# A four-layer graph-attention kernel: the heavy rows of layer 0 gathered beside the last lists, and its nodes every third step of the scan

## The chip, the cores and the metric

The program runs on one core of a Trainium2 chip. The metric is the time of one execution on the device in microseconds (us). Three runs of the kernel before gave 2599.92, 2600.12 and 2603.57 us, median 2600.12 us.

## The reference

`x` is 8192 x 128, float32. `adj` is 8192 x 8192, int32, with entries 0 and 1; row i and column j are joined with a chance that falls as 1/sqrt((1+i)(1+j)), so the first rows and columns are far denser than the last. Four attention layers run one after the other on the same adjacency:

```python
h = jnp.maximum(_layernorm(x, axis=-1), 0.0)
x = x + _L0_gnn_ref(h, adj, L0_gnn_W, L0_gnn_a)
...
def _L0_gnn_ref(x, adj, W, a):
    h = x @ W
    s_src = h @ a_src
    s_dst = h @ a_dst
    e = leaky_relu(s_src[:, None] + s_dst[None, :], 0.2)
    e = where(adj > 0, e, NEG_INF)
    return softmax(e, axis=1) @ h
```

Layer 1 has another slope, layer 2 drops weights under 1e-4, scales and adds h and an elu, and layer 3 has four heads and an elu. The kernel uses that `adj` is sparse: for each row it works only on the columns that are joined to it.

## The kernel before

**Scan.** One loop of `STEPS` = 71 steps, unrolled on every engine, reads the whole adjacency (268 MB) once and turns it into lists of edges. The work is cut into 65 items: item 0 is the 8 heaviest rows ("hub") cut in pieces of columns, item 1 the rest of tile 0, and item i the 128 rows of tile i-1. SyncE (SP) loads an item in two halves of 2 MB into a ring of three half buffers (line 774). ScalarE (ACT) turns a half into flags (L1305). VectorE (DVE) finds the flagged places, eight runs of columns for an ordinary item (L1601), and picks and sorts them (L1547 to L1590). Three steps later GpSimd (POOL) packs the found places (`pack`, L929 to L932) and marks the first slot of every row (`mark_first_slots`, L941, L951); TensorE (PE) spreads the places into lists of 128 edges, "chunks" (`list_keys`, L1040); ACT keeps them (L1330), DVE writes the column numbers into `columns` (L1610), and one step later POOL, PE and ACT make two 0/1 matrices for every chunk (`turned_blocks` L961, L1068, L1339) that SP saves in DRAM (L781, L782). Tile 0 has 33 chunks, the hub unit: their lists are made in 17 pieces of up to two chunks, at steps 13, 16, ... 61. All 64 tiles have 321 chunks.

**Nodes of layer 0.** The scan also carries the layer norm and the product with W for the 8192 nodes, a quad of four tiles at a time, 16 quads: `node_stats` (DVE, L592, L597), `node_rstd` (ACT, L605, L607), `node_normal` (POOL, L615), `node_transpose` (PE, L625), `node_relu` (ACT), `node_product` (PE, L644), `node_copy` (ACT, L661), `node_add` and `node_split` (DVE, L653 to L696), `save_table` (SP, L786). A quad enters at every fourth step: statistics at the end of DVE's step 4k, normal and transposes in step 4k+2, ReLU and product in step 4k+3, copy and split in step 4k+4, the store of its 512 table rows in SP's step 4k+7. The last quad is split behind DVE's search in step 64. `mean_begin`, `mean_product`, `mean_keep` and `save_mean` follow the loop and write the mean row of the table.

**Test.** When all lists are made and saved, DVE puts together whether any list overflowed (L1642 to L1664) and sets `s_flag`; all engines read it and branch: sparse path if none did, dense path otherwise. Only the sparse path runs with these inputs.

**Layers.** In the sparse path POOL's program is nothing but indirect DMAs (L995): for every unit (the hub unit with 33 chunks, then 26 others with 6 to 16) and every chunk it gathers 128 rows of the layer's table into a ring in SBUF, 321 gathers a layer. The ring shares its memory with the scan's buffers: the hub rows of layer 0 lie where the first two half buffers of the adjacency were. PE, DVE and ACT work on a unit once its rows are in: scores (for the hub unit a maximum over groups of four chunks, L1110 and L1724), exponentials (L1408, L1409), weighting (L1836), sums (L1177). SP streams the 0/1 matrices of the coming units (L826, L829). A unit's place in the ring can be filled again once its sums are done (unit 5 waits for unit 0). A layer's gathers wait for all 17 stores of its table.

The order is written out by hand: every engine takes its instructions strictly in program order and waits at semaphores.

## Time and profile before

| | us |
|---|---|
| median of three runs | 2600.12 |
| the profiled execution | 2606.21 |
| its span | 2604.5 |
| POOL busy | 1641.8 (63%) |
| DVE busy | 1693.5 (65%) |
| PE busy | 1392.4 (53%) |
| ACT busy | 979.7 (38%) |

The page gives busy time and share for each engine, the span in 40 slices of 65 us, and the groups of instructions. The scan takes the first third, to about 850 us; the four layers take the rest. DMA-issuing instructions of POOL are shown with their own busy time in the groups.

### The profile page before, as it was taken

The numbers are of one execution on the slowest core, as the hardware profiler recorded it, in microseconds if no ns is written. First come the engines' busy times: TensorE is split into PE (matmuls) and PEld (weight loads), VectorE is DVE, ScalarE is ACT, GpSimd is POOL, SyncE is SP. The second block draws the span as 40 slices with busy tenths as digits, with TensorE's granted clock in tenths as the row PEclk, the third lists the DMA queues.
The fourth block names the chain that finished last, engine by engine and source line by source line (L and its number), as shares of the span: only waits on it lengthen the run. The fifth ranks groups of instructions, "written<-read, shape, count | busy, mean of one in ns | idle before, by whom it ended". The sixth has DMA issues, their size and how long they took to land.

```text
span 2604.5 us, 58121 instructions
## 1 busy us (share of the span) xinstructions
PE 1392.4 (53%) x22696; PEld 1281.2 (49%) x22696; DVE 1693.5 (65%) x5375; ACT 979.7 (38%) x2108; POOL 1641.8 (63%) x2085
## 2 busy tenths in 40 slices
PE   0266544444444264556435556635786884556355
PEld 0265544444443164446435545625676773545355
DVE  6979999999998253545424445633775774676456
ACT  5568788888886111212201112211222231122122
POOL 1166565554545677777377777647777744777774
PEclk9999999999999975666655656655555556677566
DMA  8579999999996344444334444524444442445443
GB/s 299 222 298 381 368 393 397 399 405 391 410 393 251 107 117 122 116 107 118 110 78 128 103 114 113 130 72 106 106 123 111 118 116 70 106 115 139 112 123 86
DMA packets 166118, 493.12 MB, mean 189 GB/s; under 512 B 32056, under 2 KB 102288, under 8 KB 148432
## 3 DMA queue, kind: packets, MB, share of 16 engines
q1 hardware_dynamic: 120192, 400.90, 41.8%
q0 software_dynamic: 45648, 88.46, 15.8%
q8 instruction: 181, 2.97, 0.5%
q14 instruction: 97, 0.79, 0.1%
HBM read 445.69 MB, written 43.55 MB: 188 GB/s over the span
## 4 chain that ended last, share of the span: by engine, by line
POOL 45%; issue 18%; DVE 11%; DMA 10%; PE 9%; ACT 6%; SPq 1%; DVEq 0%; ACTq 0%; POOLq 0%
POOL arena L995 42%; DVE arena L1601 5%; DMA arena<-in_adj 5%; ACT arena L1305 4%; DMA owner_dram<-arena 3%; PE AG L1040 3%; PE AG L1177 2%; PE PT L1040 1%; POOL arena L941 1%; POOL arena L961 1%; DMA arena<-table,columns 1%; DVE arena L1836 1%; PE HN L644 1%; DVE stats L592 1%; PE ZT L644 1%
## 5 line engine op out<-in xcount | busy, mean ns | idle before, releaser
L995 POOL DMA_INDIRECT arena<-table,columns x1284 | 1215.0, 946 | 519.9 <-issue 396.4
L1601 DVE FIND_INDEX8 arena<-ones,arena 128x8 uint32<-128x136 bf16 (+15 forms) x592 | 635.4, 1080 | 0.0
L1177 PE MATMUL AG<-arena 128*128 128x129 f32 (+2 forms) x2568 | 549.7, 387 | 96.9 <-DVE arena L1836 95.9
L1177 PEld LDWEIGHTS AG<-arena 128*128 128x128 f32 x2568 | 491.7, 287 | 107.2 <-DVE arena L1836 106.7
L1305 ACT ACTIVATE arena<-arena 128x896 bf16<-128x896 int32 (+17 forms) x656 | 511.6, 861 | 55.3 <-DMA arena<-in_adj 44.6
L1699 DVE TENSOR_TENSOR arena<-PT,arena 128x768 bf16<-128x768 f32 (+8 forms) x78 | 72.5, 929 | 344.3 <-DMA arena<-table,columns 344.3
L961 POOL TENSOR_SCALAR arena<-iota_row,arena 128x128 bf16<-128x128 f32 x321 | 187.5, 601 | 171.6 <-DMA owner_dram<-arena 165.8
L1119 PE MATMUL D<-slot_mask,ident_b 128*128 128x16 bf16 (+3 forms) x252 | 48.4, 192 | 420.4 <-issue 404.8
L1383 ACT ACTIVATE arena<-arena 128x1536 f32<-128x1536 bf16 (+9 forms) x116 | 160.1, 1384 | 229.4 <-PE AG L1177 229.4
L1119 PEld LDWEIGHTS D<-slot_mask,ident_b 128*128 128x128 bf16 x252 | 27.3, 108 | 434.3 <-issue 434.2
L1040 PE MATMUL AG<-arena 128*128 128x3 bf16 x5808 | 167.7, 167 | 76.6 <-issue 41.6
L1040 PEld LDWEIGHTS AG<-arena 128*128 128x128 bf16 x5808 | 163.0, 105 | 88.2 <-POOL arena L941 44.7
L941 POOL TENSOR_SCALAR arena<-arena,first 128x416 bf16<-128x416 f32 (+9 forms) x63 | 116.3, 1845 | 119.9 <-ACT first L1321 119.7
L1836 DVE TENSOR_TENSOR arena<-arena,PT 128x1536 f32<-128x1536 f32 (+10 forms) x108 | 187.0, 1732 | 0.9
L1408 ACT ACTIVATE PT<-arena 128x12 f32<-128x12 f32 (+19 forms) x81 | 15.6, 193 | 393.4 <-DVE arena L1779 391.9
L1707 DVE TENSOR_TENSOR arena<-PT,arena 128x1024 bf16<-128x1024 f32 (+13 forms) x78 | 87.8, 1180 | 105.5 <-DMA arena<-table,columns 105.4
L1124 PE MATMUL D<-arena 128*128 128x16 bf16 (+3 forms) x3456 | 145.5, 196 | 0.0
L605 ACT ACTIVATE logv<-mv,eps 128x4 f32<-128x4 f32 x64 | 19.1, 298 | 329.1 <-DVE mv L597 329.0
L1136 PEld LDWEIGHTS D<-hs,arena 128*128 128x128 bf16 x3852 | 114.8, 103 | 48.7 <-DVE hs L1760 46.6
L1724 DVE CUSTOM_DVE_ANT_0 arena<-D,arena 128x512 f32<-128x512 f32 (+1 forms) x63 | 40.4, 647 | 150.0 <-PE D L1110 141.5
L1124 PEld LDWEIGHTS D<-arena 128*128 128x128 bf16 x3456 | 136.3, 108 | 0.9
L1136 PE MATMUL D<-hs,arena 128*128 128x2 bf16 (+1 forms) x3852 | 119.4, 166 | 29.6 <-DVE hs L1760 29.2
(176 smaller groups left out, 2257.4 us busy)
## 6 DMA issues: line engine op xcount, KB each, us to landing
arena<-in_adj SPq DMA_DIRECT2D x128, 2048.0 KB, 11.3
arena<-table,columns POOLq DMA_INDIRECT x1284, 2.6
table<-hs SPq DMA_DIRECT2D x48, 270.0 KB
arena<-turned_dram SPq DMA_DIRECT2D x24, 384.0 KB
arena<-owner_dram SPq DMA_DIRECT2D x24, 384.0 KB
arena<-turned_dram SPq DMA_DIRECT2D x16, 512.0 KB
arena<-owner_dram SPq DMA_DIRECT2D x16, 512.0 KB
arena<-turned_dram SPq DMA_DIRECT2D x16, 320.0 KB
```

The source lines that it names most:

```text
L941: pool.tensor_scalar(onehot[:, piece.item % 2, 0:wide], slot_numbers[:, HUB_SHIFT - SHIFT:HUB_SHIFT - SHIFT + wide], first[:, piece.item:p ...
L961: op = pool.tensor_scalar(turned_st[:, b % 2, c * P:(c + 1) * P], iota_row[:, :], listed_of(PIECES[j])[:, blk.chunk - PIECES[j].at + c, 2: ...
L995: pool.indirect_dma_start(out=rows[0:n, c, :], out_offset=None, in_=tables[l], in_offset=bass.IndirectOffsetOnAxis(ap=columns[0:n, unit.ch ...
L1040: op = nc.tensor.matmul(region[:, c, :], mark[:, at:at + P], of[:, k, :], start=k == 0, stop=k == n - 1)
L1124: op = nc.tensor.matmul(into, turned_chunk(l, unit, c), keyed[:, at:at + nh * K], start=False, stop=c == last and j == 2)
L1136: op = nc.tensor.matmul(into[:, c * 2 * nh:(c + 1) * 2 * nh], owner_chunk(l, unit, c), hs_parts[:, t, at:at + 2 * nh], start=j == 0, stop= ...
L1177: op = nc.tensor.matmul(AG[:, 256 * (t % 4):256 * (t % 4) + wide], turned32[n % 2][:, (c - first) * P:(c - first + 1) * P], rows[:, c, 0:w ...
L1305: op = nc.scalar.activation(into[:, at:at + wide], held[:, lo:lo + wide], ACT.Sign)
L1383: nc.scalar.activation(turned32[n % 2][:, 0:len(cs) * P], turned[:, at:at + len(cs) * P], ACT.Copy)\
L1601: op = nc.vector.max_index(where[:, i % 2, r, :], ones[:, 0:8], flags[i % 2][:, places[r]:places[r] + bounds[r + 1] - bounds[r] + 8])
L1707: op = nc.vector.tensor_tensor(keyed[:, j * C * nh * K:(j + 1) * C * nh * K].rearrange("p (c h k) -> p c h k", h=nh, k=K), place.unsqueeze ...
L1836: nc.vector.tensor_tensor(by_head, by_head, weights, ALU.mult).then_inc(s_weighted, 1)
```

## The change

Four parts. (1) Nodes of layer 0 enter at every third step (`NODE_EVERY`) on all five engines, with copy, reciprocal deviation and split in the step after ReLU and product. The table of a quad is stored in SP's step 3k+6. (2) The mean row is made at step 50 (`MEAN_STEP`) of the scan, in another bank (`HN`, after the last copy out of it), and stored by SP in step 54. (3) POOL gathers the 33 hub chunks of layer 0 outside the branch: chunks 0 and 1 ahead of `pack` of the last item (step 67), 2 and 3 in step 68 ahead of the last `turned_blocks`, 4 to 32 behind it, before it waits for `s_flag`. Ahead of the first it waits for all table stores, for the column numbers of the last hub piece, and for the last flags. (4) The dense path's SP waits for these gathers.

```diff
--- before.py
+++ after.py
@@ -145,6 +145,8 @@
 
 
 LAG = 3
+NODE_EVERY = 3
+MEAN_STEP = (QUADS - 1) * NODE_EVERY + 5
 HUB_FROM, HUB_EVERY = 13, 3
 HUB_PIECES = [-(-chunks // HUB_PIECE) for chunks in HUB_CHUNKS]
 hub_pieces = [Piece(i, k * HUB_PIECE, min(HUB_PIECE, HUB_CHUNKS[i] - k * HUB_PIECE), i * HUB_CHUNKS[0] + k * HUB_PIECE,
@@ -236,6 +238,11 @@
 T_PLACES = ring_places([unit.chunks for l in range(LAYERS) for unit in UNITS], T_ROOM)
 ROW_PLACES = [ring_places([unit.chunks for unit in UNITS], RING_WORDS // WIDE[l]) for l in range(LAYERS)]
 LANES = 8
+
+
+
+HUB_LISTED = max(j for j, piece in enumerate(PIECES) if piece.hub) + 1
+EARLY = [range(0, 2), range(2, 4), range(4, UNITS[0].chunks)]
 
 
 def rows_gathered(l, u, c):
@@ -701,16 +708,21 @@
             dve.wait_ge(s_z_mean, l + 1)
             nc.vector.memset(z_total[:, 0:1], 0.0)
 
+        def mean_bank(l):
+            return (PT[0] if l else HN)[:, 0:F]
+
         def mean_product(pe, l):
             pe.wait_ge(s_z_mean, l + 1)
-            nc.tensor.matmul(PT[0][:, 0:F], z_total[:, 1:2].broadcast_to([P, P]), wext[:, l, 0:F],
+            if l == 0:
+                pe.wait_ge(s_h_copied, QUADS)
+            nc.tensor.matmul(mean_bank(l), z_total[:, 1:2].broadcast_to([P, P]), wext[:, l, 0:F],
                              start=True, stop=True).then_inc(s_mean, 1)
 
         def mean_keep(dve, l, saved):
             dve.wait_ge(s_mean, l + 1)
             if saved:
                 dve.wait_ge(s_table, 16 * saved * (QUADS + 1))
-            nc.vector.tensor_copy(hbar_row[:, 0:F], PT[0][:, 0:F]).then_inc(s_hbar, 1)
+            nc.vector.tensor_copy(hbar_row[:, 0:F], mean_bank(l)).then_inc(s_hbar, 1)
 
 
         def layer_units(l):
@@ -806,13 +818,14 @@
                     for j in PIECES_OF[i - 3]:
                         for b in BLOCKS_OF[j]:
                             save_block(b)
-                if i >= 7 and (i - 7) % 4 == 0 and (i - 7) // 4 < QUADS:
-                    save_table(0, (i - 7) // 4)
+                if (i - 6) % NODE_EVERY == 0 and 0 <= (i - 6) // NODE_EVERY < QUADS:
+                    save_table(0, (i - 6) // NODE_EVERY)
+                if i == MEAN_STEP + 4:
+                    save_mean(0)
             for i in range(STEPS - 2, STEPS):
                 for j in PIECES_OF[i]:
                     for b in BLOCKS_OF[j]:
                         save_block(b)
-            save_mean(0)
 
             def stream_owners(g):
                 l, unit = g // NU, UNITS[g % NU]
@@ -862,6 +875,8 @@
                 sp.wait_ge(s_out, 16 * NU)
                 sp.nop()
             with sp.Else():
+                for group in range(HUB_GROUPS):
+                    sp.wait_ge(s_hub_gathered[group], 16 * min(BANK, UNITS[0].chunks - BANK * group))
                 for l in range(LAYERS):
                     def dense_rows(t):
                         n = t + l * TILES
@@ -962,40 +977,54 @@
                                                 listed_of(PIECES[j])[:, blk.chunk - PIECES[j].at + c, 2:3], None, ALU.is_equal)
                     op.then_inc(s_turned_st, 1)
 
+            def gather(l, unit, c):
+                lane = s_hub_gathered[c // BANK] if unit.hub else s_gathered[(l * NU + unit.u) % LANES]
+                n = rows_gathered(l, unit.u, c)
+                pool.indirect_dma_start(
+                    out=rows_of(l, unit)[0:n, c, :], out_offset=None, in_=tables[l],
+                    in_offset=bass.IndirectOffsetOnAxis(ap=columns[0:n, unit.chunk + c:unit.chunk + c + 1], axis=0))\
+                    .then_inc(lane, 16)
+
             pool.wait_ge(s_setup, 1)
             for i in range(STEPS):
                 if 0 <= i - LAG < ITEMS:
+                    if i - LAG == ITEMS - 1:
+                        pool.wait_ge(s_fixed_rows, 16 * LAYERS)
+                        pool.wait_ge(s_table, 16 * (QUADS + 1))
+                        pool.wait_ge(s_columns, HUB_LISTED)
+                        pool.wait_ge(s_flagged, 2 * ITEMS - 1)
+                        for c in EARLY[0]:
+                            gather(0, UNITS[0], c)
                     pack(i - LAG)
-                if i % 4 == 2 and i // 4 < QUADS:
-                    node_normal(pool, 0, i // 4)
+                if i % NODE_EVERY == 2 and i // NODE_EVERY < QUADS:
+                    node_normal(pool, 0, i // NODE_EVERY)
                 for j in PIECES_OF[i]:
                     mark_first_slots(j)
+                if i == ITEMS + LAG:
+                    for c in EARLY[1]:
+                        gather(0, UNITS[0], c)
                 if i:
                     for j in PIECES_OF[i - 1]:
                         turned_blocks(j)
             for j in PIECES_OF[STEPS - 1]:
                 turned_blocks(j)
+            for c in EARLY[2]:
+                gather(0, UNITS[0], c)
 
             pool.wait_ge(s_flag, 1)
             many = pool.value_load(over_int[0:1, 0:1])
             with pool.If(many < 1):
-                pool.wait_ge(s_fixed_rows, 16 * LAYERS)
                 for l in range(LAYERS):
                     pool.wait_ge(s_table, 16 * (l + 1) * (QUADS + 1))
                     for unit in UNITS:
                         free = ROW_PLACES[l][unit.u][1]
                         if due(free):
                             pool.wait_ge(s_summed_piece, turn_piece(l, free - 1, len(TURN_PIECES[free - 1])))
-                        rows = rows_of(l, unit)
                         if l == 0 and unit.u == 1:
                             pool.wait_ge(s_decoded, 2)
-                        for c in range(unit.chunks):
-                            lane = s_hub_gathered[c // BANK] if unit.hub else s_gathered[(l * NU + unit.u) % LANES]
-                            n = rows_gathered(l, unit.u, c)
-                            pool.indirect_dma_start(
-                                out=rows[0:n, c, :], out_offset=None, in_=tables[l],
-                                in_offset=bass.IndirectOffsetOnAxis(ap=columns[0:n, unit.chunk + c:unit.chunk + c + 1], axis=0))\
-                                .then_inc(lane, 16)
+                        if l or not unit.hub:
+                            for c in range(unit.chunks):
+                                gather(l, unit, c)
                 pool.nop()
             with pool.Else():
                 pool.nop()
@@ -1075,17 +1104,17 @@
                 if i >= 2:
                     for j in PIECES_OF[i - 2]:
                         turn_blocks(j)
-                if i % 4 == 2 and i // 4 < QUADS:
-                    node_transpose(pe, 0, i // 4)
+                if i % NODE_EVERY == 2 and i // NODE_EVERY < QUADS:
+                    node_transpose(pe, 0, i // NODE_EVERY)
                 for j in PIECES_OF[i]:
                     list_keys(j)
-                if i % 4 == 3 and i // 4 < QUADS:
-                    node_product(pe, 0, i // 4)
+                if i % NODE_EVERY == 0 and 0 < i // NODE_EVERY <= QUADS:
+                    node_product(pe, 0, i // NODE_EVERY - 1)
+                if i == MEAN_STEP:
+                    mean_product(pe, 0)
             for i in (STEPS - 2, STEPS - 1):
                 for j in PIECES_OF[i]:
                     turn_blocks(j)
-            pe.wait_ge(s_listed, len(PIECES))
-            mean_product(pe, 0)
             pe.wait_ge(s_hub_rows, 1)
             pe.wait_ge(s_first, ITEMS)
             nc.tensor.matmul(D[1][:, 2:3], hub_block, deg[:, 0:1], start=True, stop=True).then_inc(s_hub_rows, 1)
@@ -1360,12 +1389,13 @@
                 if i >= 1:
                     for j in PIECES_OF[i - 1]:
                         keep_lists(j)
-                if i % 4 == 1 and i // 4 < QUADS:
-                    node_rstd(act, 0, i // 4)
-                elif i % 4 == 3 and i // 4 < QUADS:
-                    node_relu(act, 0, i // 4)
-                elif i % 4 == 0 and 0 < i // 4 <= QUADS:
-                    node_copy(act, 0, i // 4 - 1)
+                quad, phase = i // NODE_EVERY, i % NODE_EVERY
+                if phase == 1 and 0 < quad <= QUADS:
+                    node_copy(act, 0, quad - 1)
+                if phase == 1 and quad < QUADS:
+                    node_rstd(act, 0, quad)
+                if phase == 0 and 0 < quad <= QUADS:
+                    node_relu(act, 0, quad - 1)
             for j in PIECES_OF[STEPS - 1]:
                 keep_lists(j)
             for i in (STEPS - 2, STEPS - 1):
@@ -1624,14 +1654,16 @@
                 if i:
                     for j in PIECES_OF[i - 1]:
                         keep_columns(j)
-                if i % 4 == 0:
-                    if 0 < i // 4 <= QUADS:
-                        node_add(dve, 0, i // 4 - 1)
-                        node_split(dve, 0, i // 4 - 1)
-                    if i // 4 < QUADS:
-                        node_stats(dve, 0, i // 4, (s_x_loaded, 16))
-            mean_begin(dve, 0)
-            mean_keep(dve, 0, 0)
+                quad, phase = i // NODE_EVERY, i % NODE_EVERY
+                if phase == 1 and 0 < quad <= QUADS:
+                    node_add(dve, 0, quad - 1)
+                    node_split(dve, 0, quad - 1)
+                if phase == 0 and quad < QUADS:
+                    node_stats(dve, 0, quad, (s_x_loaded, 16))
+                if i == MEAN_STEP:
+                    mean_begin(dve, 0)
+                if i == MEAN_STEP + 2:
+                    mean_keep(dve, 0, 0)
 
 
             dve.wait_ge(s_deg, ITEMS)
```

## Rows read from the trace of the kernel before

**Rows 1.** The page, part 2: 40 slices of 65 us, busy tenths and GB/s.
```profile
DMA  8579999999996344444334444524444442445443
GB/s 299 222 298 381 368 393 397 399 405 391 410 393 251 107 117 122 116 107 118 110 78 128 103 114 113 130 72 106 106 123 111 118 116 70 106 115 139 112 123 86
```

**Rows 2.** The page, part 5: the gathers; busy us, mean ns, idle time before, releaser.
```profile
L995 POOL DMA_INDIRECT arena<-table,columns x1284 | 1215.0, 946 | 519.9 <-issue 396.4
```

**Rows 3.** Timeline of POOL, end of scan, hub unit: start, us, instruction [idle before <-releaser].
```profile
835.84 1.82 POOL L961 TENSOR_SCALAR arena<-iota_row,arena 128x128 bf16<-128x128 f32 x3 [2.32 <-ACT arena L1330]
838.48 0.21 POOL L929 CAST arena<-arena 128x16 bf16<-128x16 f32 x1 [0.82 <-ACT arena L1316]
...
843.92 1.76 POOL L961 TENSOR_SCALAR arena<-iota_row,arena 128x128 bf16<-128x128 f32 x3 [1.49 <-ACT arena L1330]
852.66 1.19 POOL L995 DMA_INDIRECT arena<-table,columns  x1 [6.99 <-issue]
...
894.10 0.94 POOL L995 DMA_INDIRECT arena<-table,columns  x1 [0.31 <-issue]
```

**Rows 4.** Timeline of layer 0: hub sums on PE, POOL's first gather of unit 5, layer's end.
```profile
927.65 4.93 PE L1177 MATMUL AG<-arena 128*128 128x129 f32 x42
...
951.52 0.94 POOL L995 DMA_INDIRECT arena<-table,columns  x1 [0.30 <-issue]
...
1251.64 0.90 POOL L995 DMA_INDIRECT arena<-table,columns  x1 [0.30 <-issue]
1286.21 0.95 POOL L995 DMA_INDIRECT arena<-table,columns  x1 [33.68 <-DMA table<-hbar_row]
```

**Rows 5.** Timeline of DVE and SP: the test is set, the last block is saved.
```profile
847.23 0.43 SPq L782 DMA_DIRECT2D owner_dram<-arena  x1
...
851.00 0.16 DVE L1664 TENSOR_SCALAR over_int<-D 128x1 int32<-128x1 f32 x1 [0.68 <-PE D L1093]
```

**Rows 6.** Stretches of the scan: us, busy of PE, PEld, DVE, ACT, POOL, clock, DMA share, GB/s.
```profile
141.00:164.00 23.00, 18.71 (x605) 18.10 (x603) 11.79 (x31) 11.59 (x20) 17.31 (x29) 1.00 0.58 225
192.00:232.00 40.00, 23.20 (x584) 21.47 (x584) 35.70 (x89) 30.96 (x56) 29.30 (x44) 1.00 1.00 385
367.90:657.90 290.00, 140.37 (x3501) 126.00 (x3502) 280.08 (x700) 241.49 (x458) 155.26 (x252) 1.00 1.00 398
668.50:679.00 10.50, 2.84 (x64) 2.25 (x61) 10.50 (x26) 9.56 (x19) 4.60 (x9) 1.00 1.01 378
679.00:689.40 10.40, 4.26 (x59) 3.61 (x56) 10.40 (x24) 9.22 (x19) 3.00 (x7) 1.00 1.01 417
689.40:702.70 13.30, 8.93 (x296) 8.62 (x296) 12.78 (x40) 9.74 (x19) 7.01 (x12) 1.00 1.01 424
702.70:824.80 122.10, 51.96 (x1194) 45.79 (x1191) 120.06 (x295) 103.56 (x197) 56.00 (x98) 1.00 0.96 377
```

**Rows 7.** Timeline of ACT at the scan's last load.
```profile
820.83 3.80 ACT L1305 ACTIVATE arena<-arena 128x512 bf16<-128x512 int32 x3 [0.29 <-DMA arena<-in_adj]
```

**Rows 8.** Timeline of the first node steps: ACT, DVE, POOL and PE.
```profile
102.46 0.90 ACT L1289 ACTIVATE arena<-ones 128x8 bf16<-128x8 f32 x8 [7.78 <-DVE arena L1601]
...
117.65 0.87 DVE L592 BATCH_NORM_STATS2 stats<-xs 128x6 f32<-128x128 f32 x4
118.62 0.38 DVE L597 BATCH_NORM_AGGREGATE mv<-stats 128x2 f32<-128x6 f32 x4
...
125.63 3.12 POOL L615 TENSOR_SCALAR z<-xs,mv,rstd 128x128 f32<-128x128 f32 x4
...
165.35 1.21 PE L644 MATMUL HN<-wext,z_t 128*128 128x130 f32 x4
166.36 1.07 PE L644 MATMUL ZT<-wext,z_t 128*128 128x130 f32 x4
```

**Rows 9.** The split's first cast in the scan: durations min/median/max; POOL beside it.
```profile
L687 DVE CAST hs<-hs x16: 155/160/1660, 115.2 to 835.5; 128x8 bf16<-128x8 f32 x16
...
111.64 5.21 POOL L941 TENSOR_SCALAR arena<-arena,first 128x1952 bf16<-128x1952 f32 x1 [3.00 <-ACT first L1321]
```

## The prediction, made before the changed kernel ran

> **What bounds the kernel now.** I read the slices of the page first. The DMA row stands at nine tenths from the third slice to the eleventh, at 381 to 410 GB/s from the fourth on, and drops behind 850 us: a scan that reads the adjacency, then four layers [rows 1]. The groups of the page come second. POOL issues 1284 gathers of 946 ns with 396.4 us of "issue" between them, so one gather takes 0.946 + 396.4/1284 = 1.25 us, and 1284 x 1.25 = 1608 us is nearly all of the 1752 us behind the scan [rows 2]. Third, the timeline of the layers. Inside layer 0 no gather has more than 0.31 us of idle before it, also where POOL waits for a place in the ring: unit 5 starts at 951.52, the hub sums that free its place end at 927.65 + 4.93 = 932.6, so this wait had 18.9 us to spare. The next layer's first gather comes 33.7 us after the last of this one [rows 4]. So a layer is one chain: first gather, 321 gathers, tail. Whatever brings POOL to unit 1 earlier moves the end by as much; work of PE, DVE and ACT hangs on the gathers and moves with them.
>
> The start of that chain is the end of the scan. POOL is idle 0.82 us before it packs the last item, 1.49 us before the last row of `turned_blocks`, and 6.99 us before the first gather [rows 3]; this last gap is the saving of the last block (issued 847.23), the test, set at 851.00 + 0.16 = 851.16 [rows 5], and 1.5 us of branch.
>
> What bounds the scan I read from stretches. From 192 us on the DMA share is 1.00, and 0.96 in the last stretch, which ends 4 us behind the last load; before that it is 0.58 where the long lists of the first tiles are made [rows 6]. DVE is nearly as full: 280.08 of 290 us. A step without node work takes DVE 10.40 us, one with it 12.78 in 13.3 [rows 6]. The last half of the adjacency is flagged the moment it has landed, at 820.83, after ACT waited for it [rows 7]. So the end of the scan is a landing, and I take the DMA as its bound from 192 us on, with DVE 3% behind.
>
> **The head start of the gathers.** The idle time of POOL that gathers can fill is 0.82 + 1.49 + 6.99 = 9.3 us. The 1.5 us of branch stay, now between the hub unit and unit 1: at most 7.8 us gained. Forward: `turned_blocks` ends at 835.84 + 1.82 = 837.7; two gathers, the first with the 1.5 us from 852.66 to the next, 2.75, 840.4; pack and first slots (0.8 + 1.4), 842.6; `turned_blocks`, 844.4; two gathers, 846.9; `turned_blocks`, whose list has been kept by 845.0, 848.7; 29 gathers, 36.2, 884.9; branch, 886.4; with about 0.1 us at each of the five changes of work, 886.8. Unit 1 starts at 894.10 now [rows 3]. **Gain 7.3 us**, between 5.8 (idle left in the list chain as now, 2.3 us less 0.8) and 7.8.
>
> The last block is saved some 3.2 us later (848.7 against 843.92 + 1.76 = 845.7), at 850.4, and its landing, not DVE's tests, then sets the flag: near 853. That is 30 us before POOL reads it. SP's first two streams of 0/1 matrices start 2 us later; the hub's first group of maxima with them, but its last group waits for the last hub gather, so nothing comes of it. The same holds for the decoding of the columns, 5 us behind the flag and 28 us before unit 1. Cost 0, up to 1 us.
>
> **The mean row.** It costs the same matmul, copy and store at step 50, beside DVE's search; at the end it leaves a path that no longer matters. The node work behind the last search leaves too (1.1 us of DVE), and it gains nothing either: pack of the last item now stands behind two gathers. Cost 0; if DVE were the bound of the scan, 0.5 us moved, nothing added.
>
> **Nodes every third step.** All 16 quads still cost the same; what matters is where. Three terms:
>
> a) The store of quad 15 comes before the last load and not behind the scan. A store is 270 KB, 0.7 us at 398 GB/s. The stretch with such a store moves 378 GB/s, the next 417 [rows 6]; 39 x 10.5 us is 0.41 MB or 1.0 us more. Between 0.7 and 1.7, I take 1.2 us of DMA, on the path.
>
> b) The first steps. The DMA isn't full there (0.58), so delay of the list chain delays the loads. Quad 1 now comes a step earlier: ACT must wait for its statistics (0.87 + 0.38) and make the deviation (0.5) ahead of the flags of item 5, for which it starts at 102.46 without other work: 1.8 us. POOL's normal, 3.12 us, moves from a wait of 8 us into one of 3.00 us, about hidden. Then the product (165.35 to 167.43, 2.1 us) comes in step 6 and not 7, where PE's lists of 15 and 12 chunks set the pace: 3.9 us late in step 7, and some 1.5 us of it back in step 7, which has no product now [rows 8]. From step 9 on product and normal fall into waits for ACT. I take 2.4 us at 192 us, where the DMA fills; between 0 and 4.
>
> c) Denser nodes in the middle. From 367.9 to 657.9 (25 steps) there are nine statistics and not seven: 2 x (12.78 - 10.40) = 4.8 us more for DVE, 284.9 of 290 us, still under. DVE's three steps take 10.4 + 10.4 + 13.3 = 34.1, 11.4 each, where a step takes 11.6 now. Behind step 50 DVE has only 10.4 a step and the DMA alone sets the pace. Cost 0, up to 4 where DVE's small margin is lost, and down to -1 where another order frees a stall.
>
> Sum: -7.3 + 1.2 + 2.4 = -3.7 us, against the profiled execution 2606.2 (span 2604.5 and 1.7 around it) 2602.5. The median is 6.1 us under that execution, and the terms don't depend on it: 2600.1 - 3.7 = **2596.4 us**.
>
> A row speaks for one more cost: the first cast of the split takes 160 ns in the median but 1660 once, at 115.2, and it ends at 116.88, 0.03 us behind POOL's long instruction of 111.64 + 5.21 [rows 9]. The Trainium skill says of this (SBUF — State Buffer, on the shared port pair) that a DVE cast in a two-port mode and a GpSimd operation exclude each other for the whole instruction, and whoever is first blocks the other. By that rule the splits, which now fall into the steps where POOL marks the hub pieces, could each pay; with 1.5 us for 16 splits the sum would be 2620. The trace shows one such wait in 16, so I leave it out.
>
> **The rivals.** First, the nodes cost nothing and the head start stays whole: -7.3, 2592.8 us. For it: the DVE has room, and 5 us of stalls lie in the first steps that another order may free. Against: term (a) is DMA work in front of a saturated end.
>
> Second, all is given back: (a) 1.7, (b) 4, (c) 2, a sum near 0, 2600.5. For it: SP now waits for the split one step sooner, with its next load queued behind, and ACT's deviation stands ahead of flags.
>
> Third, on the other side: DVE and not the DMA is the bound of the middle. By step 50 there have been 16 node steps and not 12: 4 x 2.9 = 11.6 us (13.3 - 10.4), and they come back only where DVE is the bound again, in steps 50 to 64; if these keep their 11.1 us a step because the DMA sets them, nothing comes back. -7.3 + 2.4 + 11.6 = +6.7, 2606.8. It decides from the point where three steps with one node take more than 34.8 us. For it: DVE's 280 of 290. Against: the DMA share of 1.00 in the same stretch.
>
> That the early gathers don't run early would show as an idle POOL behind 849; the table, the hub columns and the flags they wait for are all there by 825, so I give it nothing of its own.
>
> **How the numbers follow.** The forecast has 0.45, the first rival 0.27, the second 0.18, the third 0.10. A measurement tells 0.2%, 5.2 us, from no change: faster means under 2594.9. The forecast's own spread puts 0.14 there and 0.31 within; the first rival gives 0.25 and 0.02; the second 0.15 within and 0.03 above; the third 0.10 above. Faster 0.39, same 0.48, slower 0.13. The range goes from 2589, whole head start and 4 us of freed stalls, to 2604, which leaves the third rival out.
>
> **What would show it.** In the profile after: hub gathers between POOL's last lists, none of them idle behind the last list; unit 1's first gather 7.3 us less shift than 894.1, so near 890; the last load flagged 3.6 us later than 820.8, near 824.4; that hub sums still leave unit 5 no wait; 1.00 of DMA share between 200 and 820. I am wrong if the last landing moves by less than 1 or more than 7 us, or if a wait for the ring or for the streams of the matrices opens in layer 0.

## The result: faster, by more than forecast

The changed kernel takes 2590.41 us (median of 7 runs, 2584.36 to 2593.12) beside 2600.12 us (7 runs, 2597.58 to 2605.65) for the kernel before. The ratio is 0.9956, with a 95% interval of 0.9942 to 0.9970: 11.4 us less, between 7.8 and 15.1. Forecast were 3.7 us less. The profiled execution took 2592.31 us, its span 2590.6.

Page of the kernel after, part 2, to hold against [rows 1]:

```profile
PEclk9998555555555575666655666755555665767576
DMA  8579999999996444444334444524444442445443
GB/s 300 221 271 364 377 405 400 395 411 408 406 413 259 115 126 115 121 105 120 103 86 119 109 112 112 137 63 107 108 121 112 118 118 70 104 117 137 113 122 89
```

The shape is the same. Slices 3 and 4 (130 to 260 us) move less than before, 271 and 364 GB/s beside 298 and 381. Slices 10 to 12 hold 406 to 413, where before two of them show 391 and 393.

Timeline of GpSimd (POOL) after, end of the scan and hub unit, to hold against [rows 3]:

```profile
832.98 1.76 POOL L976 TENSOR_SCALAR arena<-iota_row,arena 128x128 bf16<-128x128 f32 x3 [2.73 <-ACT arena L1359]
834.94 1.20 POOL L983 DMA_INDIRECT arena<-table,columns  x1 [0.19 <-issue]
...
839.40 1.75 POOL L976 TENSOR_SCALAR arena<-iota_row,arena 128x128 bf16<-128x128 f32 x3
841.32 1.05 POOL L983 DMA_INDIRECT arena<-table,columns  x1 [0.17 <-issue]
...
843.66 1.82 POOL L976 TENSOR_SCALAR arena<-iota_row,arena 128x128 bf16<-128x128 f32 x3
845.64 1.04 POOL L983 DMA_INDIRECT arena<-table,columns  x1 [0.17 <-issue]
...
882.30 0.95 POOL L983 DMA_INDIRECT arena<-table,columns  x1 [0.31 <-issue]
```

The idle times of 0.82, 1.49 and 6.99 us in [rows 3] are gone. The row at 882.30 is the first gather of unit 1: it comes 0.31 us behind the last hub gather, like any other, although POOL waits for the flag, reads it and branches between the two.

Timelines of VectorE, SyncE's queue, PE and POOL after: the last block is saved, the test is set, the hub sums, unit 5's first gather, the layer's end (to hold against [rows 4, 5]):

```profile
847.03 0.43 SPq L794 DMA_DIRECT2D owner_dram<-arena  x1
849.21 0.16 DVE L1696 TENSOR_SCALAR over_int<-D 128x1 int32<-128x1 f32 x1 [2.01 <-DMA owner_dram<-arena]
...
916.22 4.93 PE L1206 MATMUL AG<-arena 128*128 128x129 f32 x42
...
939.84 0.94 POOL L983 DMA_INDIRECT arena<-table,columns  x1 [0.30 <-issue]
...
1275.88 0.96 POOL L983 DMA_INDIRECT arena<-table,columns  x1 [34.15 <-DMA table<-hbar_row]
```

The flag now waits for the landing of the last block, and stands 33 us before unit 1. No wait for the ring has opened: the hub sums end at 921.2, 18.7 us before unit 5's first gather (18.9 before). ScalarE (ACT) at the scan's last load, to hold against [rows 7]:

```profile
817.54 3.80 ACT L1334 ACTIVATE arena<-arena 128x512 bf16<-128x512 int32 x3 [0.40 <-DMA arena<-in_adj]
```

**Where the time went.** The spans differ by 13.9 us. The last load is flagged 3.3 us earlier (820.83 to 817.54). From there to unit 1's first gather it was 73.3 us and is 64.8: 8.5 us. From unit 1 to the end it was 1710.4 us and is 1708.3: 2.1 us, the layers as they were. So in this pair of profiles six tenths are the head start of the gathers, and the scan, forecast 3.6 us longer, got shorter. The layers' 2.1 us have no cause that these rows show.

### The profile page after: what moved, and what is told of

It is laid out like the page before. It is cut to its first block, busy times and chain, and to the rows that moved or that the text cites. A ratio compares the mean times of both kernels' runs of the same rounds, so it can differ in the third digit from the quotient of the medians.

```text
span 2590.6 us, 58123 instructions
## 1 busy us (share of the span) xinstructions
PE 1392.5 (54%) x22696; PEld 1282.8 (50%) x22696; DVE 1697.2 (66%) x5375; ACT 982.2 (38%) x2108; POOL 1646.8 (64%) x2085
## 4 chain that ended last, share of the span: by engine, by line
POOL 45%; issue 18%; DVE 13%; DMA 11%; PE 7%; ACT 5%; SPq 1%; DVEq 0%; ACTq 0%; POOLq 0%
POOL arena L983 43%; DVE arena L1631 7%; DMA arena<-in_adj 7%; ACT arena L1334 3%; DMA owner_dram<-arena 2%; PE AG L1206 2%; PE AG L1069 2%; PE PT L1069 1%; POOL arena L956 1%; POOL arena L976 1%; DMA arena<-table,columns 1%; DVE arena L1868 1%; DVE stats L599 1%; PE ZT L632 1%; PE HN L651 1%
```

## Where the scan gained: three stretches

A stretch runs from the start of VectorE's search of one item to that of another: items 4 to 24, 24 to 48, 48 to 64. Columns: us, then busy time (instructions) of PE, PEld, VectorE (DVE), ACT, POOL, then PE's granted clock, DMA share, GB/s. Before:

```profile
102.40:367.90 265.50, 154.37 (x4276) 145.06 (x4276) 234.89 (x613) 195.99 (x368) 163.48 (x240) 1.00 0.88 343
367.90:644.30 276.40, 135.31 (x3367) 121.62 (x3367) 267.25 (x663) 231.22 (x437) 148.10 (x241) 1.00 1.00 398
644.30:824.80 180.50, 80.07 (x1916) 70.94 (x1916) 177.17 (x443) 151.86 (x292) 84.16 (x144) 1.00 0.97 387
```

After:

```profile
102.20:373.00 270.80, 159.43 (x4303) 148.68 (x4304) 240.45 (x631) 200.24 (x383) 172.00 (x249) 0.75 0.87 337
373.00:648.10 275.10, 140.98 (x3388) 126.66 (x3384) 270.95 (x691) 234.22 (x445) 154.25 (x249) 0.50 1.01 405
648.10:822.20 174.10, 70.87 (x1876) 63.37 (x1876) 171.22 (x399) 148.06 (x274) 71.70 (x128) 0.50 0.97 395
```

The first stretch got 5.3 us longer, the middle 1.3 shorter although eight quads of nodes pass in it and not six, the last 6.4 shorter, as no quad enters in it (four before). In the middle VectorE's busy time grew by 3.7 us and its idle time fell from 276.40 - 267.25 = 9.2 us to 4.2. In the last stretch its busy time fell by 6.0 us, and the stretch with it. And the DMA share is 1.00 at 398 GB/s and 1.01 at 405: a full share did not mean that the transfers could go no faster.

What ended these idle times is in the waits of the middle stretch (us in total, times, longest). Before:

```profile
ACT arena L1305 <- DMA arena<-in_adj: 17.3, 23, 1.4
...
ACT first L1321 <- PE D L1024: 14.0, 8, 3.0
...
DVE arena L1601 <- ACT arena L1305: 8.1, 6, 2.0
```

After:

```profile
ACT arena L1334 <- DMA arena<-in_adj: 25.1, 33, 1.7
...
ACT first L1350 <- PE D L1053: 5.9, 6, 2.5
...
DVE arena L1631 <- ACT arena L1334: 0.8, 2, 0.7
```

ACT copies an item's row starts (`first`) out of TensorE's bank `D`, and its next flags stand behind this copy. When TensorE is late with `D`, ACT is late with the flags, and VectorE waits. That is a chain of queues; neither the DMA nor VectorE's own work is in it. ACT's waits for the adjacency itself grew, from 17.3 to 25.1 us, but VectorE hardly waited for ACT any more (0.8 us). What made TensorE late is the subject of most of the experiments.

## The experiments

In all of them the landing of the scan's last half stands for its end. One profile of it scatters: after, e1 and e3 have the same scan and give 817.5, 819.5 and 814.4 us; their middle stretches are 275.1, 276.2 and 273.2 us. The kernel before, run again beside the experiments, had medians of 2603.53 us (e1 to e4), 2601.35 (e5 to e12) and 2601.63 (e13 to e16), so between these groups the ratios compare better than the medians.

**The head start in parts: e1, e3.** e1 keeps the nodes every third step and the early mean row, and puts all hub gathers back into the branch.

```diff
-EARLY = [range(0, 2), range(2, 4), range(4, UNITS[0].chunks)]
+EARLY = [range(0, 0), range(0, 0), range(0, 0)]
...
-                        if l or not unit.hub:
-                            for c in range(unit.chunks):
+                        for c in range(unit.chunks):
```

> The change without its gathers: nodes every third step and the mean row at step 50, the hub gathers back behind the test. Theory A (two sources: the scan ends some 3 us earlier because the last fifteen steps are free of node work, and POOL starts earlier): 3 to 6 us under before, last half of the adjacency flagged near 817.5 (before 820.8). Theory B (my prediction: the DMA sets the end of the scan, dense nodes cost 3.6 us): 0 to 3 us over before, last half near 824. Theory C (the whole gain is the head start of the gathers, the earlier scan of the one profile is scatter): within 1.5 us of before.

Measured: 2598.91 us, ratio 0.9980 (0.9971 to 0.9989). From last landing to unit 1 it is 71.6 us, before 73.3.

e3 gathers all 33 hub chunks ahead of the flag, but behind the last lists.

```diff
-EARLY = [range(0, 2), range(2, 4), range(4, UNITS[0].chunks)]
+EARLY = [range(0, 0), range(0, 0), range(0, UNITS[0].chunks)]
...
             for j in PIECES_OF[STEPS - 1]:
                 turned_blocks(j)
+            pool.wait_ge(s_fixed_rows, 16 * LAYERS)
+            pool.wait_ge(s_table, 16 * (QUADS + 1))
+            pool.wait_ge(s_columns, HUB_LISTED)
+            pool.wait_ge(s_flagged, 2 * ITEMS - 1)
```

> The change with all 33 hub gathers behind the last lists, none between them. Both theories: POOL's idle time between the last lists (0.8 + 1.5 us) is not filled, so 2 us over the change, 7 to 8 us under before. If the early four gathers do harm to the lists behind them, it is as fast as the change or faster.

Measured: 2591.79 us, 0.9960 (0.9946 to 0.9974); landing to unit 1 66.6 us. With the change's 64.8 the head start comes apart, by one profile each: 1.7 us by the mean row and the last split off the end (73.3 to 71.6), 5.0 by gathering ahead of the test (to 66.6; by the ratios 5.2), 1.8 by the four gathers between the lists (to 64.8). The last can't be told from nothing by the times (0.9960 beside 0.9956). The nodes and the mean row without the gathers make the kernel faster, by 0.2% with an interval of 0.11 to 0.29%; the prediction's view had been that they make it slower.

**A spoilt run: e2.** It was to be the gathers without the change of the nodes, e3 with `NODE_EVERY = 4`.

> The gathers without the dense nodes: nodes every fourth step as before (copy and split in step 4k+5, mean row at step 65), all 33 hub gathers behind the last lists but ahead of the test. Theory A: 5 to 7 us under before, unit 1's first gather 6 to 7 us closer to the last landed half than the 73.3 us of before. Theory B: the same. Theory C: 8 to 10 us under before, as the change itself.

Measured: 2710.39 us, 1.0410 (1.0396 to 1.0424). The new code stores a quad in SyncE's step 4k+6, one step behind its split. SyncE waits there with the next loads queued behind it. SyncE's queue in one such step, and waits of e2 between 367 and 657 us:

```profile
568.24 0.43 SPq L794 DMA_DIRECT2D owner_dram<-arena  x1
580.99 0.37 SPq L798 DMA_DIRECT2D table<-hs  x1
581.41 1.65 SPq L786 DMA_DIRECT2D arena<-in_adj  x2
...
ACT arena L1331 <- DMA arena<-in_adj: 78.2, 31, 13.1
DVE arena L1628 <- ACT arena L1331: 52.5, 8, 9.9
```

The run says nothing of the gathers; it prices a wait in front of a stream of loads. e8 is the same with the store a step later:

```diff
-                if (i - 6) % NODE_EVERY == 0 and 0 <= (i - 6) // NODE_EVERY < QUADS:
+                if (i - 7) % NODE_EVERY == 0 and 0 <= (i - 7) // NODE_EVERY < QUADS:
```

> e2_gathers_only mended: nodes every fourth step in the new order (copy and split one step behind the product, statistics in another step than the split), the store of a quad in SP's step 4k+7, two steps behind its split, and not 4k+6; all 33 hub gathers behind the last lists, ahead of the test. If SP, which waits for the split with the next loads queued behind it, made the 107 us of e2: back to 5 to 9 us under before. If the split's new place or the fourth step itself made them: still above 2650. Of the scan: theory A (late steps without nodes shorten it): last half landed near 820; theory E (the new order, statistics and split in different steps, shortens it wherever the nodes stand): near 814 to 817 as in the change.

Measured: 2599.18 us, 0.9997 (0.9988 to 1.0006). So the 107 us of e2 were SyncE's wait, and 5 to 9 us under before were not reached. Its middle and last stretch are 275.8 and 180.7 us beside the 276.4 and 180.5 of before: nodes every fourth step cost as before, so the new order inside a step is not what shortened the late steps. Its last half lands at 816.3, 4.5 us ahead of before, where the expectation had put the theory of the order; but 3.5 of these lie ahead of item 24, where the change is later and not earlier.

e8 does not price the gathers either. From its last landing to unit 1 it is 71.7 us, beside e3's 66.6, with the same gathers. `MEAN_STEP` is 65 here, so the mean row's product stands among the last lists and waits for the last split. TensorE and POOL of e8:

```profile
833.91 0.80 PE L718 MATMUL HN<-wext,z_total 128*128 128x128 f32 x2 [5.46 <-DVE z_total L707]
...
835.23 1.33 POOL L956 TENSOR_SCALAR arena<-arena,first 128x416 bf16<-128x416 f32 x1 [5.91 <-ACT first L1347]
```

Behind that product stand the next row starts, ACT waits 7.49 us for them and POOL 5.91. The gathers' 5 us were thus seen only where the nodes and the mean row end early.

**What stores and VectorE's work cost: e7, e6.** e7 is e3 with layer 0's 16 stores of the table all behind the last load.

```diff
-                if (i - 6) % NODE_EVERY == 0 and 0 <= (i - 6) // NODE_EVERY < QUADS:
-                    save_table(0, (i - 6) // NODE_EVERY)
+                if i == ITEMS:
+                    for quad in range(QUADS):
+                        save_table(0, quad)
```

> e3_behind with all 16 table stores of layer 0 issued by SP after the last load, none during the scan; the hub gathers wait for them. The time grows at the end by the stores (4.3 MB, some 11 us) and is not the question; the landing of the last half is. If the DMA is what sets the scan's end (theory B): 16 x 1.1 to 1.7 us earlier than 814 to 819, so 795 to 800. If DVE's and SP's order set it: 0 to 6 us earlier.

Measured: 2599.19 us, 0.9991 (0.9982 to 1.0001). The last half lands at 813.3, 3.8 us before the mean of the three profiles with the stores (817.1). The other way to read it: landing to unit 1 grew by 16.2 us (66.6 to 82.8) and the time by 8.1 (0.0031 of 2600), so the scan ended 8.1 earlier. The first reading lies within the scatter of one profile. As an estimate from both, a store costs the scan 0.25 to 0.5 us; the 18 to 27 us that the expectation's theory B gave all 16 are excluded.

e6 adds to the change eight statistics into a scratch tile in each of the 16 node steps.

```diff
+            if l == 0:
+                for i in range(8):
+                    nc.vector.bn_stats(more_stats[:, i, :], xs[:, quad * 4 + i % 4, :])
```

> The change with 8 more statistics (bn_stats, [128 x 512] each) on VectorE in each of layer 0's 16 node steps, into a scratch tile that nobody reads: 28 us more of VectorE's work by the 219 ns of one, 1.75 us in each node step. Theory 1 (the prediction's: the transfers bound the scan in steps 24 to 63, VectorE waits for them with a reserve of near 1 us in a step): of the 9 or so node steps in that stretch 5 to 7 us stay, those before it are hidden by the ring or not, in all the last half lands 3 to 9 us later than the change's 817.5, ratio 0.997 to 0.999. Theory 2 (VectorE with GpSimd and TensorE behind it sets the pace, as the late steps without nodes suggest, which became shorter): all of it, 24 to 28 us, 842 to 846, ratio 1.004 to 1.007. Theory 3 (stores alone were the price of nodes): nothing, 0.995 to 0.997.

Measured: 2600.79 us, 0.9997 (0.9988 to 1.0006), by the ratios 10.7 us over the change; the last half at 829.2, 11.7 later. First and middle stretch of e6:

```profile
103.70:375.90 272.20, 160.51 (x4305) 150.20 (x4306) 248.56 (x680) 200.12 (x383) 171.75 (x249) 1.00 0.87 335
375.90:658.90 283.00, 144.24 (x3436) 128.80 (x3434) 279.68 (x753) 232.95 (x449) 154.53 (x249) 1.00 1.00 393
```

In the middle VectorE's busy time grew by 8.7 us and the stretch by 7.9; in the first it grew by 8.1 and the stretch by 1.4. In the middle VectorE has no reserve: its work sets the pace there. In the first steps its idle time takes most of it. The expectation had 28 us of added work; the busy time shows 17. The 11.7 us lie between its theories 1 (3 to 9 us) and 2 (24 to 28 us). In the change itself VectorE's busy time grew by 5.6 us in the first stretch; by e6, work alone does not account for the 5.3 us that this stretch lost.

**The place of the nodes: e4, e5, e10, e12.** These four start the nodes at step 9, 10, 11 or 12; stores and mean row move with them, and everything else is the change's. The hub pieces stay at steps 13, 16, 19, ..., so the start decides which part of the nodes' work shares a step with them.

```diff
+NODE_FROM = 9
...
-                if i % NODE_EVERY == 2 and i // NODE_EVERY < QUADS:
-                    node_normal(pool, 0, i // NODE_EVERY)
+                at = i - NODE_FROM
+                if at >= 0 and at % NODE_EVERY == 2 and at // NODE_EVERY < QUADS:
+                    node_normal(pool, 0, at // NODE_EVERY)
```

> The change with the nodes shifted by nine steps: first quad at step 9, last at 54, still every third step and in the same phase to the hub pieces. The first heavy steps are then free of node work. Theory A (the late steps without nodes are what shortens the scan, the early 8 us of delay are caught up by step 24): the late gain is lost again, 2 to 4 us over the change. Theory D (the early delay is carried to the end): 2 to 5 us under the change, last half landed near 813.

> e4_from9 with all nodes one step later, so in another phase to the hub pieces: normal and transposes fall into the steps in which POOL and PE make the hub's first slots at 0 mod 3, the product into the steps of the hub lists (1 mod 3), where PE has 5.4 us more. If the phase matters: 3 us or more over e4. If only the first steps matter: within 1.5 us of e4.

> The gathers as in the change; nodes of layer 0 every third step, counted from step 11 of the scan (the change: 0; e4: 9; e5: 10). So the node steps stand in the third of the three possible places beside the middle instructions, which keep theirs. Theory (the place of the node steps beside the hub pieces' selection and saves decides, one in three is bad): the last half lands near 811 to 815 us and the time is 2586 to 2591, ratio 0.994 to 0.996, if this place is a good one as e4's is. Rival (each later start costs, because more of the nodes then lie under the late steps and their stores): later than e5, the last half near 829 to 832 and 2601 to 2605, ratio 1.000 to 1.002.

> The gathers as in the change; nodes every third step from step 12: the same place beside the hub pieces as e4 (from 9), three steps on. By the theory that the place decides: as e4, the last half at 809 to 814 us, 2585 to 2589, ratio 0.9930 to 0.9950; a microsecond or two better if the first steps, which still fill the ring of loads, gain from three more steps without nodes. By the rival that a later start costs by itself: 3 to 5 us above e4, ratio 0.995 to 0.997.

**Stores against the hub pieces' saves: e9, e11.** e9 is e4 with the stores a step later, into the steps in which SyncE saves hub pieces. e11 is e5 with its stores two steps later, out of them.

```diff
-                at = i - NODE_FROM - 6
+                at = i - NODE_FROM - 7
```

> e4_from9 with every store of the table one step later in SP's order (three steps behind the split, as before the change). If SP still loses time at these waits with two steps between: 2 to 5 us under e4. If two steps are enough: the same as e4 within 1.5 us.

> e5 (nodes every third step from step 10, 1.0009) with the table's stores two steps of SyncE later: 3k + 18 in place of 3k + 16, so that none is queued in the same step as a hub piece's save (steps 13, 16, 19, ...); the nodes' work on TensorE, ScalarE, VectorE and GpSimd stays where e5 has it. Theory A (e5 lost its 15 us because stores and hub pieces' saves stood in one step of SyncE and held the loads behind them): the last half lands at 811 to 816 us in place of 828.8, ratio 0.994 to 0.996. Theory B (what collides is on the engines: the nodes' normal, turn and product beside the hub pieces' selection in the same step): no change from e5, the last half at 826 to 831, ratio 1.000 to 1.002. e9, which moved the stores alone into the hub saves' steps and cost about 4.5 us, lets me expect a part: 5 us off e5 by its size, the rest stays.

**The hub pieces moved instead: e15, e16.** The change with `HUB_FROM` 14 or 12 in place of 13. Beside the pieces the nodes stand as in e10 (e15) and as in e5 (e16), though they start at step 0 as in the change.

> The change with the hub pieces one step later (HUB_FROM 14 in place of 13), nodes from step 0 as in the change. Beside the hub pieces the nodes now stand as in e10. Theory (the relative place decides): a cost of 15 to 25 us against the change, the last half at 832 to 842, ratio 1.002 to 1.005. Rival (the nodes' own start or the steps' own parity decides): as the change, the last half at 815 to 820, 0.995 to 0.997.

> The change with the hub pieces one step earlier (HUB_FROM 12). Beside them the nodes now stand as in e5. Its stores (SyncE's steps 3k + 6) now share a step with the saves of a hub piece (12, 15, ... and three behind), as e5's did. Theory (the relative place decides): 8 to 15 us later than the change, the last half at 826 to 834, ratio 0.999 to 1.002. Rival: as the change, 815 to 820, 0.995 to 0.997; or earlier still, since the pieces end a step earlier.

**Marks and lists first: e13, e14.** e10 and e4 with another order inside a step: GpSimd marks the pieces' first slots ahead of the nodes' normal, and TensorE makes the pieces' lists ahead of the nodes' transposes.

```diff
-                    node_normal(pool, 0, at // NODE_EVERY)
                 for j in PIECES_OF[i]:
                     mark_first_slots(j)
+                at = i - NODE_FROM
+                if at >= 0 and at % NODE_EVERY == 2 and at // NODE_EVERY < QUADS:
+                    node_normal(pool, 0, at // NODE_EVERY)
```

> e10 (nodes every third step from step 11, 1.0042, last half at 834.4 us), with another order inside a step: GpSimd marks the first slots of the step's pieces ahead of the nodes' normal, and TensorE makes the pieces' lists ahead of the nodes' transposes. Theory (e10's place is dear because the normal, 3.1 us, stands in the hub piece's step in front of the marks; the 200 products of that step's lists start later by it, the next row starts behind them, and ScalarE holds the flags behind their copy): most of the 23 us comes back, the last half at 812 to 820, ratio 0.995 to 0.998, and ScalarE's wait for TensorE's row starts in steps 24 to 47 falls from 29.6 us to under 12. Rival (any place of normal and transposes in this step is dear, as GpSimd's and TensorE's work adds up whatever its order): the last half at 830 to 836, 1.003 to 1.005.

> e4 (nodes from step 9, the good place, 0.9937) with the same order inside a step as e13. Here the normal's step has no hub piece. Theory: little to gain, as the waits are short already, and the transposes now end later for ScalarE's ReLU: the last half at 808 to 813 us, ratio 0.9925 to 0.9950. Rival (marks first helps every step): 3 to 6 us under e4, ratio 0.9915 to 0.9925.

All of them together, by what of the nodes shares the hub piece's step. "Middle" is the length of the middle stretch, "first" ACT's wait for TensorE's row starts in it, "flags" VectorE's wait for ACT's flags in it (us):

| run | shares the hub piece's step | middle | first | flags | last half lands | ratio (interval) |
|---|---|---|---|---|---|---|
| before | each in turn | 276.4 | 14.0 | 8.1 | 820.8 | 1 |
| after | copy, split | 275.1 | 5.9 | 0.8 | 817.5 | 0.9956 (0.9942 to 0.9970) |
| e3, the change's scan | copy, split | 273.2 | 5.3 | 0 | 814.4 | 0.9960 (0.9946 to 0.9974) |
| e8, every fourth step | each in turn | 275.8 | 14.1 | 4.0 | 816.3 | 0.9997 (0.9988 to 1.0006) |
| e4, from 9 | copy, split | 273.0 | 7.9 | 0.2 | 810.9 | 0.9937 (0.9924 to 0.9951) |
| e12, from 12 | copy, split | 273.2 | 4.5 | 0.8 | 810.3 | 0.9949 (0.9936 to 0.9962) |
| e9, e4's stores at the saves | copy, split | 274.6 | 1.6 | 0.6 | 818.3 | 0.9962 (0.9948 to 0.9975) |
| e5, from 10 | statistics, product | 282.8 | 13.5 | 3.0 | 828.8 | 1.0009 (0.9997 to 1.0020) |
| e11, e5's stores off the saves | statistics, product | 278.2 | 18.7 | 2.1 | 824.6 | 0.9991 (0.9979 to 1.0002) |
| e16, pieces at 12 | statistics, product | 286.6 | 16.0 | 2.9 | 832.8 | 1.0014 (1.0004 to 1.0023) |
| e10, from 11 | normal, transposes | 289.3 | 29.6 | 12.9 | 834.4 | 1.0042 (1.0029 to 1.0055) |
| e15, pieces at 14 | normal, transposes | 289.0 | 27.5 | 11.9 | 833.3 | 1.0002 (0.9991 to 1.0013) |
| e13, e10 with marks first | normal, transposes | 274.3 | 8.1 | 0 | 816.1 | 0.9949 (0.9930 to 0.9968) |
| e14, e4 with marks first | copy, split | 273.8 | 2.5 | 0 | 813.0 | 0.9919 (0.9900 to 0.9938) |

In e12 ACT takes the last half up at 811.45 without having waited; in the other rows it takes it up as it lands. Of what was expected, e5, e12 and e16 came out as the theory of the place had it, e4 as its theory D. e10 missed: it had been expected in a good place, and is later than its rival too (829 to 832, up to 2605 us). e9 was to gain or to change nothing, and lost. In e15 the landing came as the theory had it, the time (11 us over the change, not 15 to 25) did not.

Four things follow.

First, the place decides, and not the start: 9 and 12 are alike, 10 and 11 between them are 15 to 26 us slower, and moving the pieces under unmoved nodes gives the middle stretch of e10 again (289.0 beside 289.3). e15's whole time came out better than e10's by 11 us, more than the 1 us of its landing tells; why is open.

Second, the cause of the worst place is shown by taking it away: e13 differs from e10 in the order inside a step alone and takes 22.9 us less (2589.38 beside 2612.25). The rows of one such step, timelines of POOL, TensorE (PE), ACT and DVE in e10:

```profile
518.74 3.13 POOL L623 TENSOR_SCALAR z<-xs,mv,rstd 128x128 f32<-128x128 f32 x4
521.84 1.66 POOL L958 TENSOR_SCALAR arena<-arena,first 128x544 bf16<-128x544 f32 x1
...
523.56 1.87 PE L1072 MATMUL PT<-arena 128*128 128x3 bf16 x64 [0.52 <-POOL arena L958]
525.29 3.86 PE L1072 MATMUL AG<-arena 128*128 128x3 bf16 x137
531.41 1.64 PE L1072 MATMUL AG<-arena 128*128 128x3 bf16 x55 [2.26 <-issue]
532.91 0.57 PE L1056 MATMUL D<-deg,arena 128*128 128x1 f32 x2
...
533.51 0.17 ACT L1354 ACTIVATE first<-D 128x1 f32<-128x1 f32 x1 [3.37 <-PE D L1056]
...
543.68 0.09 DVE L1635 MATCH_VALUE_LOAD arena<-ones,arena 128x8 f32 x1 [1.51 <-ACT arena L1338]
```

and in e13, the same step:

```profile
513.72 1.66 POOL L958 TENSOR_SCALAR arena<-arena,first 128x544 bf16<-128x544 f32 x1
...
516.50 3.12 POOL L623 TENSOR_SCALAR z<-xs,mv,rstd 128x128 f32<-128x128 f32 x4
...
515.43 1.92 PE L1072 MATMUL PT<-arena 128*128 128x3 bf16 x64 [1.69 <-POOL arena L958]
...
525.29 0.43 PE L1056 MATMUL D<-deg,arena 128*128 128x1 f32 x2
...
525.75 0.17 ACT L1354 ACTIVATE first<-D 128x1 f32<-128x1 f32 x1 [0.61 <-PE D L1056]
```

In e10 the normal's 3.13 us (518.74) hold the marks, the marks hold the lists of two pieces (523.56 to 533.05), these hold the next item's row starts (532.91), ACT waits 3.37 us for them with its next flags behind, and VectorE 1.51. In e13 the marks come first, and ACT waits 0.61. The order was changed on GpSimd and on TensorE at once, so what each of the two gives is not known.

Third, the stores seem to matter where they meet the saves of the hub pieces in one step of SyncE: e9 lands 7.4 us behind e4 and takes 4.5 more, e11 lands 4.2 ahead of e5 and takes 3.1 less. In both pairs the intervals overlap, and e11's 4.2 lie within the scatter of one profile, so neither pair shows it alone. e16, in e5's place and with stores at the saves, lands 8.2 us behind e11, and there the intervals part, narrowly; but its nodes start elsewhere. By the landings e11's is a quarter of e5's loss against e4 (17.9 us). The rest of it goes with the statistics and the product in the hub piece's step; that was seen in three runs (e5, e11, e16) and not taken apart.

Fourth, in the same place nodes that start late land earlier than nodes from step 0: e4's first stretch ends at 364.1 us, e12's at 362.4, the change's at 373.0. At the last landing 6 to 7 us of the 9 to 11 are left, against the mean of the three profiles with the change's scan; by the times it is 3 to 4, with intervals that overlap the change's.

e14 is the fastest kernel, 2581.51 us (2579.66 to 2584.18). That is 5.2 us under e4 (2586.71), where the rival of its expectation had it. But the intervals of the two overlap, and e14's profiled scan ends 2 us later than e4's, so what the order adds in the good place stays open.

## Why the prediction missed, by its own steps

- **Head start 7.3 us, 5.8 to 7.8.** Mechanism right, size off: 8.5. The forward sum ran to unit 1 with 1.5 us of branch behind the hub unit; measured is 0.31 us of idle there, the pause between any two gathers. The list chain's idle time fell to 0 between the early gathers, as worked out.
- **Last block saved 3.2 us later, flag near 853, at no cost.** Right. The scan's end moved by -3.3 us against the trace before; with this, 849.21 + 0.16 = 849.4 us answers to 852.7. The flag waited 2.01 us for the last block's landing, as said.
- **The mean row at no cost.** Held as a part of the sum: e1 shows that its leaving gives 1.7 us where nothing else covers the end, and with the gathers ahead of the flag it is inside the 8.5.
- **(a) Quad 15's store +1.2 us.** Too dear. 16 stores gone moved the scan by 4 to 8 us, 0.25 to 0.5 each. The term rests on a rate read from one stretch of 10.5 us (378 GB/s) and scaled to a cost on the path, as if the DMA were alone on it.
- **(b) First steps +2.4 us, 0 to 4.** Right in sign, too small: VectorE's search of item 8 starts 5.7 us later, that of item 20 8.4 later, that of item 24 5.1 later.
- **(c) Denser nodes 0, -1 to +4.** This is the step that failed. The middle gave 1.3 us and the late steps 6.4. That "the DMA alone sets the pace" behind step 50 was wrong: without nodes these steps fell from 11.28 us (180.5 / 16) to 10.88, at 395 GB/s where before they had 387. The DMA share of 1.00 was taken for a bound. The last stretch is the firm part: the seven kernels whose nodes end before it (the change, e1, e3, e6, e7, e15, e16) have 172 to 176 us in it, those with nodes in it 178 to 184, e2 left aside. The middle's 1.3 us alone would be within the scatter of e1 and e3. A count was off as well: the 16th quad enters at step 45, so there are eight statistics up to step 48 and not nine.
- **The sum of the scan.** +1.2 + 2.4 + 0 was +3.6 against -3.3 at the landing. By the stretches it is +5.3 - 1.3 - 6.4 = -2.4 us, and of the 0.9 more at the landing 0.2 lie ahead of item 4's search and 0.7 between the last landing and item 64's. The landing's 3.3, the head start's 8.5 and the layers' 2.1 are the span's 13.9.

Of the rivals, the first (2592.8, nodes at no cost) gave the number that came nearest, but by stalls that another order frees in the first steps; the gain lay in the late ones, and the first steps paid. The third had the right premise, VectorE's bound in the middle (e6: 7.9 us of 8.7 come through), and the wrong price. It charged each quad that passes step 50 earlier 2.9 us (four of them; by the order before, 13 quads and not 12 had entered by then), with a refund only if VectorE paces the late steps. The refund was 6.4 us, beside 6.0 us less of VectorE's busy time, and in its place beside the hub pieces a quad costs less. Three steps take 10.63 + 11.87 + 11.88 = 34.4 us in the middle, under the 34.8 from which the rival was to decide. A step with nothing of a quad but transposes and normal takes 10.6 us, so a quad costs 34.4 - 3 x 10.6 = 2.6 us; before, by the same base, (276.4 - 24 x 10.6) / 6 = 3.7. In e10 it is (289.3 - 254.4) / 8 = 4.4, in e5 3.6, in e4 2.3. Every fourth step a quad meets each of the three places in turn, and the mean of 2.3, 3.6 and 4.4 is 3.4, near the 3.7 of before and the 3.6 of e8. These prices are estimates. The base leaves the work of the eight hub pieces in them, shared by eight quads or by six, and the change's 2.6 is not apart from e4's 2.3 (e1 and e3 give 2.7 and 2.4). By this working "every third step" gained by fixing the nodes in the good place, at the same distance as the hub pieces; the density that the prediction weighed was second to it.

The timeline of the first node steps shows a wait that (b) left out. ACT, VectorE and SyncE's queue after, to hold against [rows 8]:

```profile
102.28 0.30 ACT L612 ACTIVATE logv<-mv,eps 128x4 f32<-128x4 f32 x1 [9.03 <-DVE mv L604]
...
115.57 1.66 DVE L694 CAST hs<-hs 128x8 bf16<-128x8 f32 x1
...
118.09 0.38 SPq L798 DMA_DIRECT2D table<-hs  x1
118.52 2.32 SPq L786 DMA_DIRECT2D arena<-in_adj  x2
```

The quad's store waits for the split and stands in front of two halves of the adjacency, issued from 118.52 on; before, the first of these went out at 111.52. Term (b) counted ACT's wait and the product; only the second rival had named this queue. How much of the 5.7 us is its part was not measured.

The first split's cast takes 1.66 us here, as once before [rows 9], and ends at 117.23, 0.03 us behind POOL's 5.21 us instruction of 111.99. The Trainium skill (SBUF — State Buffer, on the shared port pair) says that a DVE operation in a two-port mode and a GpSimd operation shut each other out for a whole instruction. The trace agrees for this one cast; again it is one of the scan's 16 (157 to 1658 ns, median 162). Leaving the 1.5 us per split out of the sum was right.

## What to carry to other kernels

Where two chains of work recur in one unrolled loop, give them the same distance and try all positions of the one beside the other before anything is said of density. The same distance alone is no gain: e10, in the worst position, was 13 us slower than e8 with its nodes at every fourth step. Here the three places lay 25 us apart in time (2586.71 to 2612.25), and exchanging two calls inside a step, on each of two engines, made the worst (then 2589.38) nearly as good as that best. Where a long instruction of one engine stands ahead of a short one that others queue behind, put it behind. A DMA share of 1.00 is no proof of a bound: add work to the next-fullest engine and see whether it comes through.

## What was unexpected of the hardware

TensorE's granted clock fell in the change's scan from its upper level (2.4 GHz, 1.00) to its lower (1.2 GHz, 0.50), and stayed there to the scan's end. Windows of the kernel after, columns as above:

```profile
192.00:232.00 40.00, 23.93 (x580) 22.06 (x580) 36.54 (x98) 31.51 (x57) 31.81 (x50) 1.00 0.98 385
232.00:281.00 49.00, 28.46 (x781) 26.71 (x781) 43.86 (x123) 37.53 (x71) 31.00 (x45) 0.55 0.94 370
281.00:332.00 51.00, 32.05 (x866) 29.64 (x863) 46.52 (x123) 39.46 (x75) 33.00 (x51) 0.50 0.94 368
```

TensorE was busy 60% of the time ahead of the fall and 58% in the window that holds it. It cost nothing to be seen: e4's middle stretch at 0.50 and e12's at 1.00 have the same work in the same place and take 273.0 and 273.2 us, with TensorE busy 140.60 and 141.01 us. And of the change's seven timed runs the two with a mean clock of 0.76 took 2590.41 and 2593.12 us, the five with 0.62 to 0.64 between 2584.36 and 2592.81.

A wait for a flag that has long been set, a register load and a branch showed no time of their own on GpSimd between two gathers, where [rows 3, 5] had shown 1.5 us from the flag to the first gather. Both hold: behind a wait that ends late the 1.5 us are seen, between queued gathers they are not.
